# A two-layer graph network on one core: its start, the last rows of the first layer and a Newton step put in another order

## The chip, the core and the metric

The kernel runs on one core of a Trainium2 chip. A time is the device time of one execution in microseconds (us); the time of a kernel is the median of its runs. The kernel before took 985.37 us in the median of 3 runs (984.44 to 985.86).

## What is computed

The reference takes 4096 nodes with 256 features (x), an adjacency matrix of 4096 x 4096 and the weights of two layers. Cut to what matters:

```python
node_att = softmax(x @ node_w, axis=0)
h = x @ edge_w
e = where(adj > 0, h @ h.T, NEG_BIG)
support = x @ weight
y = layernorm(x + (adj * node_att * softmax(e, axis=1)) @ support + bias)
A = adj + eye(n)
d = sum(A, axis=0) ** -0.5
out = layernorm(y + tanh((d[:, None] * A * d[None, :]) @ y @ W.T + b))
```

## The kernel before, in words

The nodes are 32 blocks of 128 rows. Each float32 operand of a large product is split into a high and a low float16 half, and a product is made of three terms of halves (high by high, high by low, low by high) on TensorE. In the kernel ScalarE makes the high halves and VectorE the low halves. Everything is written out by hand: each engine has its own list of instructions in one fixed order, and semaphores join the lists. All DMAs are issued by SyncE (SP) in its order.

**Start.** x comes in 8 groups of 512 rows (`load_group`, line 249). For each group ScalarE writes the high half (`high_x`, line 648), VectorE the low half (`low_x`, line 898), and SP transposes both by DMA into `xT` (`transpose_group`, line 252; lines 254 and 257). TensorE then projects a group twice: `project_h` (line 394, matmuls of 512 columns at line 401, 12 for a group) gives the transposed h, and `project_support` (line 405, matmuls of 257 columns at line 419, 24 for a group in two halves) gives the support and, in the 257th column, the node logits. Groups 0 to 3 are projected to both in turn, groups 4 to 7 at first to h only. ScalarE and VectorE copy the results out of PSUM in halves (`high_h` and `low_h`, lines 655 and 904; `high_support` and `low_support`, lines 660 and 911). The weights are loaded once and split in the same way (lines 738, 739 and 925), W1 of the second layer at lines 290, 753 and 936, with its transposes at line 305. PSUM holds three pairs of banks E[0] to E[2] and one pair O2; h goes to E[0] and E[1] in turn.

**First layer.** A block's scores are 4 pieces of 1024 columns (`scores`, line 430; 12 matmuls a piece, line 447). For each piece ScalarE turns the adjacency into a penalty (`negate`, line 674) and into bytes (`to_bytes`, line 681), VectorE adds the penalty and takes the maximum (`mask_and_max`, line 942; the operation is at line 951) and checks the adjacency for values that are not numbers (`check`, line 885; line 894). `row_max` (line 956) joins the four maxima. ScalarE then takes the exponentials (`exps`, line 701) and the high parts (`high_part`, line 706), VectorE the low parts (`low_part`, line 961; line 963). SP transposes each piece of weights by DMA (`transpose_piece`, line 313; line 319), and TensorE multiplies them with the support (`product`, line 452; lines 460 and 462). TensorE is one block ahead with its scores: scores of block i + 1 come before the product of block i. After the scores of block 0 it makes the support of groups 4 to 7. VectorE's list in this stretch is at lines 1071 to 1105, ScalarE's at 736 to 793. The softmax over the nodes needs the maximum of all logits (line 1087), which GpSimd takes over the partitions with an all-reduce (line 616); VectorE waits for it (line 1088) ahead of the masks of block 1. GpSimd also scales W1 (line 620), adds the bias to x row block by row block (`add_bias`, line 588) and makes the first layer's reciprocal square roots (`rsqrt`, line 591). From block 2 on the blocks run in a loop.

**Between the layers.** The adjacency of two blocks at a time is stored as packed bytes (`store_pair`, line 273) and later read back transposed (`load_transposed`, line 343, and `load_transposed_half`, line 347). The last product has the column degrees in its midst (`degrees`, line 468).

**Second layer.** TensorE aggregates 8 groups of 4 blocks (`aggregate`, line 511; line 505) and applies W1 (`linear`, line 492). VectorE normalises each block; the last two blocks share one chain of small operations with three Newton steps (lines 1273 to 1277).

A second path for inputs on which the byte form does not hold follows behind; it is not taken here, and nothing of it is changed.

The order of the last transposes of the first layer on SP is this:

```python
load_transposed(0, pair_rows(0))
store_pair(NB - 1, pair_rows(NB // 2 - 1))
load_transposed_half(1, 0, at_half)
for w in range(W):
    transpose_piece(NB - 1, 1, w)
load_transposed_half(1, 1, at_loaded[1])
```

## Time and profile before

| what | value |
|---|---|
| runs, median | 985.37 us |
| the profiled execution | 984.99 us |
| its span (first to last instruction) | 983.2 us |
| TensorE busy | 954.8 us, 97% |
| VectorE busy | 745.1 us, 76% |
| ScalarE busy | 612.1 us, 62% |
| GpSimd busy | 176.0 us, 18% |
| mean busy share of the 16 DMA engines, 1 to 11 us | 0.96 |
| the same, 77 to 86 us | 1.04 |
| the same, 739 to 745 us | 0.00 |

All times within the execution are from the start of the span. The table gives sums; the order of the work is read from the timeline, where each entry has its start, its length, its engine and its line, and in brackets the idle time of the engine before it and what ended it. PE is TensorE's matmuls, DVE VectorE, ACT ScalarE, POOL GpSimd, SPq SyncE's queue that issues the DMAs. A share of DMA over 1 counts packets that overlap.

### The profile page before, as it was taken

What the parts mean: (1) busy time and instruction counts of PE and PEld (TensorE: products, weight loads), DVE (VectorE), ACT (ScalarE), POOL (GpSimd) and SP (SyncE); (2) the same over time, 40 slices, a digit from 0 to 9 for tenths busy, and PEclk for the clock granted to TensorE, in tenths of its full rate; (3) what the DMA queues carried; (4) which work ended last, traced back from release to release, by engine and by line L of the source; (5) the groups of instructions that cost most, each with busy time, mean ns of one, the idle gap of its engine ahead of it and who ended that gap; (6) DMA issues with size and microseconds to landing.
All of it is one profiled execution on the core that took longest, in us unless ns stands there. A gap on an engine that the chain in (4) does not pass through costs nothing.

```text
span 983.2 us, 17035 instructions
## 1 busy us (share of the span) xinstructions
PE 954.8 (97%) x5248; PEld 510.8 (52%) x5248; DVE 745.1 (76%) x1878; ACT 612.1 (62%) x762; POOL 176.0 (18%) x495
## 2 busy tenths in 40 slices
PE   5999999999999999999999999999989999999995
PEld 3554555555555555555555555555544544444474
DVE  4689889898888989789898898988973444455476
ACT  5578888788788887887887878878842000000010
POOL 1002142131431213223132221323120000000000
PEclk9999999999999999999999999999999999999998
DMA  9959999899988999889998899988891344423401
GB/s 237 237 137 245 199 269 237 203 244 208 255 234 197 243 204 256 235 199 242 207 247 227 217 241 206 241 221 243 181 205 24 76 105 99 89 54 87 102 23 35
DMA packets 372067, 182.13 MB, mean 185 GB/s; under 512 B 352576, under 2 KB 361792, under 8 KB 361792
## 3 DMA queue, kind: packets, MB, share of 16 engines
q1 hardware_dynamic: 372032, 181.70, 76.4%
q8 instruction: 18, 0.29, 0.1%
q14 instruction: 17, 0.14, 0.0%
HBM read 72.35 MB, written 20.97 MB: 95 GB/s over the span
## 4 chain that ended last, share of the span: by engine, by line
PE 84%; DVE 3%; SPq 2%; DMA 1%; issue 1%; ACT 0%; DVEq 0%
PE s_E L447 30%; PE s_O L460 20%; PE s_E L505 19%; PE s_O L462 10%; PE s_E L497 2%; PE s_E L548 2%; DMA s_PT<-s_M 1%; SPq L319 1%; SPq L344 1%; SPq L348 0%; DMA s_PT<-s_X 0%; DVE s_junk L894 0%; DVE s_M L963 0%; DVE s_nt L1023 0%; DVE s_colsum L976 0%
## 5 line engine op out<-in xcount | busy, mean ns | idle before, releaser
L447 PE MATMUL s_E<-s_hT,s_hI 128*128 128x512 f16 x1536 | 337.1, 379 | 3.2 <-DVE s_piecemax L951 2.1
L460 PE MATMUL s_O<-s_sup,s_PT 128*128 128x512 f16 x1024 | 336.2, 380 | 3.1 <-DMA s_PT<-s_X 3.1
L462 PE MATMUL s_O<-s_sup,s_PT 128*128 128x256 f16 x1024 | 279.9, 273 | 0.0
L447 PEld LDWEIGHTS s_E<-s_hT,s_hI 128*128 128x128 f16 x1536 | 149.9, 98 | 181.9 <-issue 2.9
L505 PE MATMUL s_E<-s_M,s_hT 128*128 128x512 fp8e4 x896 | 197.5, 379 | 0.0
L702 ACT ACTIVATE s_M<-s_M,s_negmax 128x1024 f32<-128x1024 f32 x128 | 145.5, 1137 | 51.7 <-DVE s_negmax L958 51.7
L460 PEld LDWEIGHTS s_O<-s_sup,s_PT 128*128 128x128 f16 x1024 | 100.5, 98 | 124.9 <-issue 5.0
L894 DVE SCALAR_TENSOR_TENSOR s_junk<-s_A 128x1024 f16<-128x1024 f32 x128 | 159.5, 1246 | 0.0
L951 DVE CUSTOM_DVE_ANT_0 s_M<-s_E,s_negs 128x1024 f32<-128x1024 f32 x128 | 156.4, 1222 | 0.3 <-issue 0.3
L712 ACT ACTIVATE s_M<-s_M 128x1024 f16<-128x1024 f32 x96 | 101.5, 1057 | 65.4 <-DVE s_M L963 58.0
L505 PEld LDWEIGHTS s_E<-s_M,s_hT 128*128 128x128 f16 x896 | 87.7, 98 | 100.5
L678 ACT ACTIVATE s_negs<-s_A 128x1024 bf16<-128x1024 f32 x128 | 127.2, 1041 | 0.8 <-DMA s_A<-in_adj_dram 0.8
L963 DVE SCALAR_TENSOR_TENSOR s_M<-s_M 128x1024 f16<-128x1024 f32 x96 | 122.0, 1271 | 4.6
L686 ACT ACTIVATE s_U<-s_A 128x2048 uint8<-128x2048 f32 x64 | 121.3, 1897 | 0.0
L826 ACT ACTIVATE s_A<-s_A 128x256 f32<-128x256 f32 x32 | 13.3, 417 | 160.3 <-DVE s_A L1202 160.3
L462 PEld LDWEIGHTS s_O<-s_sup,s_PT 128*128 128x128 f16 x1024 | 100.5, 98 | 15.1
L600 POOL TENSOR_TENSOR s_nt<-s_ny 128x1 f32<-128x1 f32 x96 | 19.2, 200 | 453.0 <-DVE s_ny L1007 448.0
L963 DVE SCALAR_TENSOR_TENSOR s_X<-s_M,s_X 128x1024 f16<-128x1024 f32 x32 | 39.2, 1225 | 60.7 <-ACT s_X L712 60.7
L1202 DVE SCALAR_TENSOR_TENSOR s_A<-s_E,s_dunscaled,s_b_sb 128x256 f32<-128x256 f32 x32 | 15.4, 483 | 90.9 <-PE s_E L497 90.5
L604 POOL TENSOR_TENSOR s_nt<-s_nt,s_consts 128x1 f32<-128x1 f32 x96 | 37.6, 392 | 7.7 <-POOL s_nt L602 0.3
L589 POOL TENSOR_TENSOR s_x<-s_x,s_b_sb 128x256 f32 (+1 forms) x32 | 38.5, 1204 | 1.3 <-issue 1.2
L976 DVE TENSOR_TENSOR s_colsum<-s_colsum,s_U 128x4096 uint16<-128x4096 uint16 x16 | 36.7, 2293 | 1.4
(129 smaller groups left out, 700.2 us busy)
## 6 DMA issues: line engine op xcount, KB each, us to landing
s_A<-in_adj_dram SPq DMA_DIRECT2D x64, 1024.0 KB, 5.2
adj<-s_U SPq DMA_DIRECT2D x16, 1024.0 KB, 5.0
s_x<-in_x_dram SPq DMA_DIRECT2D x8, 512.0 KB, 4.6
out_dram<-s_A SPq DMA_DIRECT2D x32, 128.0 KB, 1.7
s_PT<-s_M SPq DMA_TRANSPOSE x96, 4.5
s_PT<-s_X SPq DMA_TRANSPOSE x32, 4.4
s_M<-adj SPq DMA_TRANSPOSE x17, 7.1
s_PT<-in_L_gnn_edge_w_dram SPq DMA_DIRECT2D x1, 256.0 KB, 4.1
```

Source lines behind the costliest of these rows:

```text
L447: last = nc.tensor.matmul(E[w % NE][:, half * CH:(half + 1) * CH], hI[:, b, s, k, :], hT[:, m, k, col:col + CH], start=(n == 0), stop=(n = ...
L460: nc.tensor.matmul(O[b][:, :], PT[:, w, t * P:(t + 1) * P], sup[:, j, :], start=(j == 0), stop=False)
L462: last = nc.tensor.matmul(O[b][:, 0:D], PT[:, w, PC + t * P:PC + (t + 1) * P], sup[:, j, 0:D], start=False, stop=(j == NB - 1))
L505: last = nc.tensor.matmul(HB[b][k], G[:, jj, s * D + k * P:s * D + (k + 1) * P], AT8[:, 2 * b:2 * b + 2, jj * 2 * P:(jj + 1) * 2 * P], sta ...
L589: nc.gpsimd.tensor_tensor(rows(x1, i), rows(x1, i), b0_sb[:, :], ALU.add).then_inc(x_biased, 1)
L678: nc.scalar.activation(negs[:, w, :], A[:, w // HW, (w % HW) * PC:(w % HW + 1) * PC], ACT.Copy, bias=NEG_BIG, scale=-NEG_BIG).then_inc(neg ...
L686: nc.scalar.activation(U_lanes[:, h * HALF:(h + 1) * HALF, b], A[:, h, :], ACT.Copy, scale=BYTE_ONE).then_inc(u_ready, 1)
L702: nc.scalar.activation(M[:, b, w * PC:(w + 1) * PC], M[:, b, w * PC:(w + 1) * PC], ACT.Exp, bias=negmax[:, b:b + 1], scale=1.0, accum_out= ...
L712: nc.scalar.activation(HL[b][w][:, 0:PC], M[:, b, w * PC:(w + 1) * PC], ACT.Copy, scale=P_SCALE).then_inc(p_high, 1)
L894: nc.vector.scalar_tensor_tensor(out=junk[:, w % 2, :], in0=a, scalar=1.0, in1=a, op0=ALU.is_equal, op1=ALU.not_equal, accum_out=unequal[: ...
L951: nc.vector.tensor_tensor_reduce(out=M[:, b, w * PC:(w + 1) * PC], in0=E[w % NE], in1=negs[:, w, :], scale=1.0, scalar=-3.0e38, op0=ALU.ad ...
L963: nc.vector.scalar_tensor_tensor(out=HL[b][w][:, PC:2 * PC], in0=M[:, b, w * PC:(w + 1) * PC], scalar=P_SCALE, in1=HL[b][w][:, 0:PC], op0= ...
```

## The change

It has six parts.

1. The first group of x is loaded, split and transposed in two halves; w0 and the node weights come ahead of the edge weights and have a semaphore of their own. TensorE begins with 34 matmuls on a tile of zeros (into E[1]), then makes the first half of the support of group 0, then its h, then the other half.
2. The h projections of groups 6 and 7 go to O2 and E[2], and the first piece of the scores of block 0 comes ahead of them.
3. W1 is loaded behind the adjacency of block 0 and split later: its high half between the two byte conversions of block 0, its low half behind VectorE's fourth check. Its two transposes are issued behind the two refills of the adjacency.
4. The row maximum of block 0 comes ahead of the fourth check; the support copies of groups 4 and 5 come earlier in ScalarE's list.
5. On GpSimd the first four bias additions and the scaling of W1 come ahead of the two all-reduces of the node softmax.
6. The four transposed pieces of the last block are issued ahead of the first half of `load_transposed_half(1, ...)`, and in the Newton steps of the last two blocks three operations on both columns become two operations on each column.

The diff, cut to its core:

```diff
+        WARM = 34
+        h_pairs = [E[0], E[1]] * 3 + [O2[:, :], E[2]]
...
+            def transpose_first(half):
+                signal = xt_half if half == 0 else xt_loaded[0]
+                done, cols = half + 1, slice(half * CH, (half + 1) * CH)
+                sp.wait_ge(x_high, done)
+                sp.dma_start_transpose(xT[0][:, 0, 2 * half:2 * half + 2, :, :].rearrange("p r k n -> p (r k) n"),
+                                       xs[0][:, 0, cols]).then_inc(signal, 16)
+                sp.wait_ge(x_split, done)
+                sp.dma_start_transpose(xT[0][:, 1, 2 * half:2 * half + 2, :, :].rearrange("p r k n -> p (r k) n"),
+                                       xs[0][:, 1, cols]).then_inc(signal, 16)
...
-            load_group(0)
-            sp.dma_start(edge_sb, edge_w.rearrange("(k p) d -> p k d", p=P)).then_inc(w_loaded, 16)
-            sp.dma_start(w0n[:, :, 0:D], w0.rearrange("(k p) d -> p k d", p=P)).then_inc(w_loaded, 16)
-            sp.dma_start(w0n[:, :, D:D + 1], node_w.rearrange("(k p) d -> p k d", p=P),
-                         allow_slow_non_contiguous=True).then_inc(w_loaded, 16)
+            for r in range(0, GR, 2):
+                sp.dma_start(x1[:, r:r + 2, :], x_rows[:, r:r + 2, :]).then_inc(x_loaded[0] if r else x_half, 16)
+                if r == 0:
+                    sp.dma_start(w0n[:, :, D:D + 1], node_w.rearrange("(k p) d -> p k d", p=P),
+                                 allow_slow_non_contiguous=True).then_inc(w0_loaded, 16)
+            sp.dma_start(w0n[:, :, 0:D], w0.rearrange("(k p) d -> p k d", p=P)).then_inc(w0_loaded, 16)
+            sp.dma_start(edge_sb, edge_w.rearrange("(k p) d -> p k d", p=P)).then_inc(edge_loaded, 16)
             load_group(1)
-            transpose_group(0)
+            for half in range(2):
+                transpose_first(half)
             load_group(2)
             load_group(3)
             transpose_group(1)
             load_group(4)
-            sp.dma_start(w1_sb.rearrange("p (o d) -> p o d", d=D), w1.rearrange("(o p) d -> p o d", p=P)
-                         ).then_inc(w_loaded, 16)
...
             for h in range(2):
                 sp.dma_start(A[:, h, :], adj_halves[0, h]).then_inc(a_loaded[h], 16)
-            for s in range(2):
-                sp.wait_ge(w1_split, s + 1)
-                sp.dma_start_transpose(w16[:, s, :, :, :].rearrange("p o k n -> p (o k) n"), w1_halves[s]
-                                       ).then_inc(wt_loaded, 16)
+            sp.dma_start(w1_sb.rearrange("p (o d) -> p o d", d=D), w1.rearrange("(o p) d -> p o d", p=P)
+                         ).then_inc(w1_loaded, 16)
             for b, (dest, source) in enumerate(((b0_sb, b0), (b1_sb, b1))):
...
             for h in range(2):
                 refill_adj(0, h, adj_halves[1, h])
+            for s in range(2):
+                sp.wait_ge(w1_split, s + 1)
+                sp.dma_start_transpose(w16[:, s, :, :, :].rearrange("p o k n -> p (o k) n"), w1_halves[s]
+                                       ).then_inc(wt_loaded, 16)
...
-            load_transposed_half(1, 0, at_half)
             for w in range(W):
                 transpose_piece(NB - 1, 1, w)
+            load_transposed_half(1, 0, at_half)
             load_transposed_half(1, 1, at_loaded[1])
...
-                if g >= 2:
+                if g >= NG - 2:
+                    pe.wait_ge(sup_split, g + 1)
+                elif g >= 2:
                     pe.wait_ge(h_split, g - 1)
...
+            pe.wait_ge(warm_ready, 1)
+            for _ in range(WARM):
+                nc.tensor.matmul(E[1][:, 0:CH], junk[:, 0, 0:P], junk[:, 0, 0:CH], start=True, stop=True)
+            pe.wait_ge(w_split, 1)
+            pe.wait_ge(xt_half, 32)
+            project_support(0, range(1))
             pe.wait_ge(w_split, 2)
-            for g in range(NG // 2):
+            project_h(0)
+            project_support(0, range(1, 2))
+            for g in range(1, NG // 2):
                 project_h(g)
                 project_support(g)
-            for g in range(NG // 2, NG):
-                project_h(g)
...
-                        pe.wait_ge(h_split, (NG - 1, NG, NG, NG)[w])
-                        pe.wait_ge(sup_split, NG)
+                        pe.wait_ge(h_split, (NG - 3, NG - 2, NG, NG)[w])
...
-            scores(0, 0, first=True)
+            for g in range(NG // 2, NG - 2):
+                project_h(g)
+            scores(0, 0, range(1), first=True)
+            for g in range(NG - 2, NG):
+                project_h(g)
+            scores(0, 0, range(1, W), first=True)
...
+            pool.wait_ge(b_loaded[0], 16)
+            pool.wait_ge(b_loaded[1], 16)
+            pool.wait_ge(x_split, NG + 1)
+            add_bias(0)
+            add_bias(1)
+            add_bias(2)
+            add_bias(3)
+            pool.wait_ge(wt_loaded, 32)
+            nc.gpsimd.tensor_scalar(w16[:, 2, :, :, :].rearrange("p o k n -> p (o k n)"),
+                                    w16[:, 0, :, :, :].rearrange("p o k n -> p (o k n)"), 1.0 / HM_SCALE, None,
+                                    ALU.mult).then_inc(w1_scaled, 1)
             pool.wait_ge(node_dve, 1)
             nc.gpsimd.partition_all_reduce(small[:, 1:2], small[:, 0:1], P, RMAX).then_inc(node_pool, 1)
...
-            high_x(0)
-            act.wait_ge(w_loaded, 48)
+            for half in range(2):
+                act.wait_ge(x_loaded[0] if half else x_half, 16)
+                nc.scalar.activation(xs[0][:, 0, half * CH:(half + 1) * CH],
+                                     x1[:, 2 * half:2 * half + 2, :].rearrange("p r d -> p (r d)"),
+                                     ACT.Copy, scale=X_SCALE).then_inc(x_high, 1)
...
-            for h in range(2):
-                to_bytes(0, 0, h, first=True)
+            to_bytes(0, 0, 0, first=True)
+            act.wait_ge(w1_loaded, 16)
+            nc.scalar.activation(w1_halves[0], w1_sb, ACT.Copy, scale=W1_SCALE).then_inc(w1_split, 1)
+            to_bytes(0, 0, 1, first=True)
...
+            high_support(4)
             act.wait_ge(negmax_ready, 1)
             exps(0, 0, 0)
-            high_support(4)
             exps(0, 0, 1)
+            high_support(5)
             act.wait_ge(w1_split, 2)
             high_part(0, 0, 0, first=True)
-            high_support(5)
...
+            nc.vector.memset(junk[:, 0, 0:CH], 0.0).then_inc(warm_ready, 1)
...
             for w in range(W):
                 mask_and_max(0, 0, w, first=True)
+                if w == W - 1:
+                    row_max(0, 0)
                 check(0, w, first=True)
-            row_max(0, 0)
+                if w == W - 1:
+                    dve.wait_ge(w1_split, 1)
+                    nc.vector.scalar_tensor_tensor(out=w1_halves[1], in0=w1_sb, scalar=W1_SCALE, in1=w1_halves[0],
+                                                   op0=ALU.mult, op1=ALU.subtract, accum_out=w1_guard[:, :]
+                                                   ).then_inc(w1_split, 1)
...
             for _ in range(RSQRT_STEPS):
-                link(nc.vector.tensor_tensor(nt[:, :], ny[:, :], ny[:, :], ALU.mult))
-                link(nc.vector.tensor_tensor(nt[:, :], nt[:, :], nvh[:, :], ALU.mult))
-                link(nc.vector.scalar_tensor_tensor(out=ny[:, :], in0=nt[:, :], scalar=1.5, in1=ny[:, :],
-                                                    op0=ALU.add, op1=ALU.mult))
+                for b in range(2):
+                    mark(nc.vector.scalar_tensor_tensor(out=nt[:, b:b + 1], in0=ny[:, b:b + 1], scalar=nvh[:, b:b + 1],
+                                                        in1=ny[:, b:b + 1], op0=ALU.mult, op1=ALU.mult))
+                join()
+                for b in range(2):
+                    mark(nc.vector.scalar_tensor_tensor(out=ny[:, b:b + 1], in0=nt[:, b:b + 1], scalar=1.5,
+                                                        in1=ny[:, b:b + 1], op0=ALU.add, op1=ALU.mult))
+                join()
```

## Rows read from the trace of the kernel before

**Rows 1.** Timeline (start us, length us, engine, line), TensorE's first matmuls of 512 columns.

```profile
10.47 4.38 PE L401 MATMUL s_E<-s_M,s_X 128*128 128x512 f16 x12 [10.47 <-DMA s_M<-s_PT]
...
17.34 2.75 PE L401 MATMUL s_E<-s_M,s_X 128*128 128x512 f16 x12
```

**Rows 2.** Timeline, the seventh h projection and VectorE's first and fourth mask.

```profile
39.55 5.35 PE L401 MATMUL s_E<-s_M,s_X 128*128 128x512 f16 x24 [1.11 <-DMA s_M<-s_PT]
...
47.69 1.22 DVE L951 CUSTOM_DVE_ANT_0 s_M<-s_E,s_negs 128x1024 f32<-128x1024 f32 x1
...
55.44 1.23 DVE L951 CUSTOM_DVE_ANT_0 s_M<-s_E,s_negs 128x1024 f32<-128x1024 f32 x1
```

**Rows 3.** Timeline, 86 to 99 us: two entries of GpSimd, and TensorE's wait.

```profile
86.40 1.73 POOL L620 TENSOR_SCALAR s_w<-s_w 128x512 f16<-128x512 f16 x1 [8.97 <-issue]
...
88.21 4.06 POOL L589 TENSOR_TENSOR s_x<-s_x,s_b_sb 128x256 f32<-128x256 f32 x3
...
98.45 2.76 PE L447 MATMUL s_E<-s_hT,s_hI 128*128 128x512 f16 x12 [1.34 <-DVE s_piecemax L951]
```

**Rows 4.** Timeline, 707 to 717 us: SP's issues, the split of the last block's first piece, TensorE.

```profile
707.36 4.85 SPq L348 DMA_TRANSPOSE s_M<-adj  x1
...
708.23 1.23 DVE L963 SCALAR_TENSOR_TENSOR s_X<-s_M,s_X 128x1024 f16<-128x1024 f32 x1 [0.79 <-ACT s_X L712]
...
712.40 2.62 SPq L319 DMA_TRANSPOSE s_PT<-s_X  x1
...
716.78 0.46 PE L460 MATMUL s_O<-s_sup,s_PT 128*128 128x512 f16 x1 [3.12 <-DMA s_PT<-s_X]
```

**Rows 5.** Windows: stretch, its length, busy time by engine, granted clock, DMA share, GB/s.

```profile
717.00:720.00 3.00, 3.00 (x11) 1.51 (x10) 2.77 (x13) 0.00 (x0) 0.19 (x1) 0.50 1.14 213
```

**Rows 6.** Line 257, the transpose issued at 11.1 us alone: from issue to landing.

```profile
DMA to landing us min/median/max: 5.5/5.5/5.5
```

**Rows 7.** Timeline, VectorE from the first support copies to the masks of block 1.

```profile
59.74 0.69 DVE L915 SCALAR_TENSOR_TENSOR s_sup<-s_O,s_sup 128x512 f16<-128x512 f32 x1 [1.86 <-ACT s_sup L664]
...
62.72 0.69 DVE L915 SCALAR_TENSOR_TENSOR s_sup<-s_E,s_sup 128x512 f16<-128x512 f32 x1 [1.53 <-ACT s_sup L664]
...
73.83 0.18 DVE L1087 TENSOR_REDUCE s_small<-s_logits 128x1 f32<-128x32 f32 x1
...
74.81 1.23 DVE L951 CUSTOM_DVE_ANT_0 s_M<-s_E,s_negs 128x1024 f32<-128x1024 f32 x1
...
77.11 1.22 DVE L951 CUSTOM_DVE_ANT_0 s_M<-s_E,s_negs 128x1024 f32<-128x1024 f32 x1
```

**Rows 8.** Lines 894 (check) and 951 (mask): duration ns min/median/max, first and last start.

```profile
L894 DVE SCALAR_TENSOR_TENSOR s_junk<-s_A x128: 1210/1218/1754, 48.8 to 695.7; 128x1024 f16<-128x1024 f32 x128
...
L951 DVE CUSTOM_DVE_ANT_0 s_M<-s_E,s_negs x128: 1216/1224/1226, 47.7 to 703.4; 128x1024 f32<-128x1024 f32 x128
```

**Rows 9.** Line 616, GpSimd's first all-reduce: its change of the operation set.

```profile
L616 POOLq MODIFY_POOL_CONFIG  x2: 1/1/1, 15.2 to 15.3; - x2
```

**Rows 10.** Waits of GpSimd: who waited for whom, us in total, times, longest.

```profile
POOL s_ident L582 <- issue: 10.2, 1, 10.2
...
POOL s_guard L641 <- DVE s_guard L1191: 6.1, 1, 6.1
```

**Rows 11.** Line 319, the transposed pieces: time from issue to landing.

```profile
DMA to landing us min/median/max: 4.2/4.4/6.3
```

**Rows 12.** Line 348, the two half transposes of the stored adjacency: issue to landing.

```profile
DMA to landing us min/median/max: 7.2/7.3/7.4
```

**Rows 13.** Timeline, VectorE's last chain: two independent operations, the nine Newton operations' ends.

```profile
977.26 0.17 DVE L1268 TENSOR_SCALAR s_nv<-s_meanvar 128x2 f32<-128x2 f32 x1
977.34 0.16 DVE L1269 TENSOR_SCALAR s_nvh<-s_meanvar 128x2 f32<-128x2 f32 x1
...
977.74 0.16 DVE L1274 TENSOR_TENSOR s_nt<-s_ny 128x2 f32<-128x2 f32 x1
...
979.31 0.16 DVE L1276 SCALAR_TENSOR_TENSOR s_ny<-s_nt,s_ny 128x2 f32<-128x2 f32 x1
```

More of the change, by code:

```diff
@@ L400, in project_h, with project_support @@
                     for n, (k, s, t) in enumerate(terms):
-                        last = nc.tensor.matmul(E[g % 2][:, m * CH:(m + 1) * CH], edge16[:, s, k, m * P:(m + 1) * P],
+                        last = nc.tensor.matmul(h_pairs[g][:, m * CH:(m + 1) * CH], edge16[:, s, k, m * P:(m + 1) * P],
                                                 xT[g][:, t, :, k, :], start=(n == 0), stop=(n == len(terms) - 1))
                 last.then_inc(h_ready, 1)
-            def project_support(g):
-                for half in range(2):
+            def project_support(g, halves=range(2)):
+                for half in halves:
                     m = 2 * g + half
@@ L421, in project_support, with scores @@
                     last.then_inc(sup_ready, 1)
+            pe.wait_ge(warm_ready, 1)
[4 more added lines that the diff above has]
+            project_support(0, range(1))
             pe.wait_ge(w_split, 2)
-            for g in range(NG // 2):
+            project_h(0)
+            project_support(0, range(1, 2))
+            for g in range(1, NG // 2):
                 project_h(g)
                 project_support(g)
-            for g in range(NG // 2, NG):
-                project_h(g)
-            def scores(i, b, first=False, second=False):
+            def scores(i, b, pieces=range(W), first=False, second=False):
                 pe.wait_ge(hi_staged, i + 1)
@@ L434, in scores @@
                     pe.wait_ge(e_masked, W * i)
-                for w in range(W):
+                for w in pieces:
                     if first:
-                        pe.wait_ge(h_split, (NG - 1, NG, NG, NG)[w])
-                        pe.wait_ge(sup_split, NG)
+                        pe.wait_ge(h_split, (NG - 3, NG - 2, NG, NG)[w])
                     if second:
@@ L649, in high_x @@
                 act.wait_ge(x_loaded[g], 16)
+                if g == NX:
+                    act.wait_ge(xt_half, 32)
                 if g >= NX:
@@ L906, in low_h @@
                 nc.vector.scalar_tensor_tensor(
-                    out=hT[:, 1, :, g * CH:(g + 1) * CH], in0=E[g % 2].rearrange("p (k n) -> p k n", k=KD),
+                    out=hT[:, 1, :, g * CH:(g + 1) * CH], in0=h_pairs[g].rearrange("p (k n) -> p k n", k=KD),
                     scalar=1.0 / (X_SCALE * EDGE_SCALE), in1=hT[:, 0, :, g * CH:(g + 1) * CH],
@@ L920, in low_support @@
                                             1.0 / (X_SCALE * W0_SCALE), None, ALU.mult).then_inc(sup_split, 1)
-            low_x(0)
-            for n, (halves, whole, scale) in enumerate(((edge16, edge_sb, EDGE_SCALE), (w0n16, w0n, W0_SCALE))):
+            nc.vector.memset(junk[:, 0, 0:CH], 0.0).then_inc(warm_ready, 1)
+            for half in range(2):
+                cols = slice(half * CH, (half + 1) * CH)
+                dve.wait_ge(x_high, half + 1)
+                nc.vector.scalar_tensor_tensor(
+                    out=xs[0][:, 1, cols], in0=x1[:, 2 * half:2 * half + 2, :].rearrange("p r d -> p (r d)"),
+                    scalar=X_SCALE, in1=xs[0][:, 0, cols], op0=ALU.mult, op1=ALU.subtract).then_inc(x_split, 1)
+            for n, (halves, whole, scale) in enumerate(((w0n16, w0n, W0_SCALE), (edge16, edge_sb, EDGE_SCALE))):
                 dve.wait_ge(w_high, n + 1)
```

36 lines of the change are left out of this document (13 added, 23 removed).

## The prediction

> **What bounds the kernel now.** I read first who waited for whom on TensorE, because nearly every stretch of this kernel is a row of back-to-back matmuls; then the order of instructions around each place where that row breaks. TensorE waits in few places. Its first matmul comes at 10.47 us, and the first twelve of 512 columns take 4.38 us where the next twelve take 2.75 [rows 1]: the pace is that of the lower clock level (1.2 GHz) before it is that of the upper (2.4 GHz). It then waits 1.11 us for transposes of x ahead of the seventh h projection [rows 2], 1.34 us for VectorE's first mask in the scores of the third block [rows 3], and 3.12 us for the first transposed piece of the last block [rows 4]. After that stall the granted clock stands at 0.50 for 717 to 720 us [rows 5]; after the one of 1.34 us it did not fall, as the next twelve matmuls took 2.76 us. Between these places TensorE is continuous, so what is gained ahead of the block loop reaches the end, and so does what is gained between the loop and the aggregation. The reader is to see a few breaks, not an average.
>
> **The change part by part.**
>
> *Start.* The halves of x, the early weights and the 34 matmuls on zeros let TensorE reach its first real matmul earlier and at the upper level. Twelve at 0.216 us and 0.16 for the last one's end make the 2.75, and eight at 0.43 with four at 0.216 the 4.4 [rows 1]; so 8 zero matmuls at 0.43 and 26 at 0.216 take 9.0 us; from about 1.2 us (the zeroed tile needs no load) they end at 10.2. Group 0 then needs 5.2 us, so the second h projection could start at 15.4. But its transposed x landed at 11.1 + 5.5 = 16.6 us [rows 6]. The queue carries the same bytes ahead of it after the change (x groups 0 to 3, both weights, two groups of transposes), only in another order, so I leave that landing at 16.5. TensorE stood there until 17.34, so this is a gain of 0.8 us, not the 5 that the first matmul suggests. Bounds: 0, if the four half transposes hold the queue up, and 1.0, because later groups land only about that much ahead. Taking W1's load out of this queue (a quarter of a MB) gives later groups the 0.8 us that they need to keep up.
>
> *Scores before the last two h projections.* One piece of scores, twelve matmuls (2.6 us), now covers the 1.11 us. VectorE gains little by it: the last h projection ends 2.6 us further down the order, ScalarE converts the adjacency only after its copy, and the first mask starts at about 47.9 us (now 47.69 [rows 2]).
>
> *VectorE's chain to the second block.* Four mask and check pairs are now paced by TensorE: 7.75 us from the first mask to the fourth. Free of it a pair takes 2.30 us [rows 7], so three take 6.9: 0.85 less. Against this go four bias additions of GpSimd, which move from 88.21 us (three of them, 4.06 us [rows 3]) to about 49 us, when the biases have landed. Beside POOL work the check goes from 1.22 to at most 1.75 us, while the mask never exceeds 1.23 in 128 [rows 8]; two checks at 0.55 cost 1.1. The fourth mask so ends at about 57.1, now 56.6. From there to the node maximum VectorE idles 1.86 + 1.53 us for support copies [rows 7]. Copying the first support group ahead of the exponentials, and the next ahead of the high part, leaves about 1.0 of that; W1's low half, 0.7 us, moves into it. 73.83 becomes 72.7: a gain of 1.1.
>
> *GpSimd's order.* Six operations and three DMA waits now stand ahead of the node all-reduce. W1's transposes are issued behind two refills of the adjacency on SP, whose second waits for the fourth check (58.4 us); they land at about 64.5, and the scaling (1.73 us [rows 3]) ends near 66. Only then can GpSimd change its operation set for the all-reduce. Now this starts at 15.2 us [rows 9] and is hidden. After the change it must fit between 66 and 73. Rows give up to 10.2 us and 8.97 us for the two changes that stood alone, and at most 6.1 for the one before line 641, where VectorE was the last [rows 3, 10]; the table's DMA shares are 0.96 and 1.04 beside the first two and 0.00 beside the third. I take 7.5, between them as DMA is part busy there, and so a delay of 0.4. Bounds: 0 and 3. The Trainium skill (GPSIMD Engine Reference, 2.1 Instruction dispatch) puts such a load of code at about 6 us; by that the delay would be 0 and the sum 0.4 better.
>
> *The bias additions gone from 88 us.* There they and the scaling stretch four checks or low parts by 0.55 and 0.43: 2.1 us on a VectorE chain that has no idle time from 74.66 to TensorE's stall of 1.34 at 98.45. With them gone that stall goes: 1.3 gained. Together 1.1 - 0.4 + 1.3 = 2.0 when the loop begins. What is late next is the first mask of the second block, for which TensorE waits about 2 us.
>
> *End of the loop.* Now a half transpose of the stored adjacency is issued at 707.36 and holds SP until 712.21; the last block's first piece is issued at 712.40, though VectorE has split it at 709.4 [rows 4]. It lands 4.2 us later [rows 11]. Issued first, it lands no sooner than 709.5 + 4.2 = 713.7 and no later than the half transpose did, 707.36 + 7.2 = 714.6 [rows 12], which stood behind the same store. TensorE is free at 713.68 and now starts at 716.78. I take 714.2: 2.6 us. The lower clock level goes too, as the wait is then under the 1.3 us after which the clock stayed up: 3.8 us at half pace (716.78 to 720.6) are 1.9. What is late next is the moved half transpose, the first the aggregation needs. It goes out behind the fourth piece (split at 716.4), near 718.5, and with 7.2 to 7.4 us lands at 725.7 to 725.9. TensorE gets there at 725.4, so 0.4 goes back. Together 4.1; bounds 5.0 (no stall) and 2.5.
>
> *Newton steps at the tail.* Nine chained operations, from 977.74 to 979.31 one each 0.196 us [rows 13], become twelve in six linked pairs. Two independent ones follow at 0.08 us [rows 13], so a pair takes 0.28 and six take 1.7, against 1.76; those with two pointer scalars are longer, and I take a loss of 0.1, between a gain of 0.1 and a loss of 0.6. The Trainium skill (VectorE: DVE Perf Modes, Rules for kernel authors) speaks against this edit: in a chain the count of operations matters, not the semaphores. By it twelve at 0.196 would lose 0.6.
>
> Sum: 2.0 + 4.1 - 0.1 = 6.0 us. The profiled execution took 984.99 us (span 983.2 and 1.8 around it), 0.4 under the median of 985.37. From the first I get 979.0, from the second 979.4, and I give 979.4, as runs are compared by medians.
>
> **The rivals.**
>
> *The operation set comes late (0.2).* If the change takes the 9.0 us of [rows 3], the all-reduce can start at 75, 2 us late. TensorE, which reaches the fourth piece of the second block's scores at 73.5, then waits about 3.6 us, longer than the 3.1 after which the clock fell, and loses 1.9 more. The loop then begins 1.5 us later than now, not 2.0 earlier, but the loop's end still pays: 983.0. For it: both changes beside DMA traffic took 9 to 10 us. Against: the one of this very operation took at most 6.1.
>
> *The same, and slower than before (0.06).* This decides from an all-reduce that starts later than about 77.5 us: 4.4 us past need, and with 1.9 for the clock it eats 2.0 + 4.1. That takes W1's transposes landing 2 us later and the full 10.2: 66.5 + 1.73 + 10.2 = 78.4, and near 986.3 us; each microsecond beyond costs one. Nothing else waits on it earlier, so no other part would show it.
>
> *The aggregation waits for its half transpose (0.1).* If it is issued near 720, the wait is 2 us or more, the lower level comes back, and the loop's end gives about 0.4: 983.1. For it: the 7.4 us of the same form behind the same pieces. Against: DMA bytes ahead of it are fewer.
>
> *The zero matmuls hold TensorE up (0.04).* At 0.43 us throughout they take 14.5 us, and real work then starts at the lower level: the second h projection begins near 22.6, 5.3 us late, of which later waits absorb about 1.7: 983.1. Nothing in the trace shows how soon TensorE can start, nor what zeros do.
>
> **How the numbers follow.** The main case, 977 to 981.5, has 0.6; in its better half nothing waits for the operation set and the piece lands at 713.7. About 0.2% (2.0 us) is what a measurement of this kernel can tell from no change. Main is faster; the three rivals near 983 stand on the edge, 0.2 of their 0.34 faster and 0.13 the same; the slower rival is slower. So 0.81 faster, 0.13 same, 0.06 slower. The range for 8 in 10 goes from 976.8 (the bounds of loop and start together) to 983.3, which takes in the edge cases.
>
> **What would show it.** Right: the second h projection of TensorE at about 16.5 us and no wait before the seventh; GpSimd's all-reduce within 0.3 us of VectorE's node maximum near 72.7; no wait at the fourth piece of the third block's scores; checks at 1.22 us around 90 us; in the last block no wait over 1 us and granted clock 1.00; the Newton steps within 0.2 us of 1.76. Wrong: an idle GpSimd ended by "issue" ahead of the all-reduce, a granted clock of 0.50 anywhere after 16 us, or a wait of TensorE for the stored adjacency's transpose.

## The result and the profile after

The changed kernel takes 982.73 us in the median of 12 runs (980.05 to 984.25), the kernel before 985.4 us beside it: a ratio of 0.9974, 95% interval [0.9967, 0.9982]. It is faster by 2.7 us; 6.0 were forecast (979.4 us, range 976.8 to 983.3). Its runs lie 4.2 us apart, those of the kernel before 2. The profiled execution took 981.51 us (span 979.7), at the low end.

Who waited for whom on TensorE (engine, tile and line, what it waited for, us in total, times, longest), after:

```profile
PE s_E L473 <- DVE s_piecemax L991: 2.1, 1, 2.1
PE s_E L423 <- DMA s_M<-s_PT: 1.9, 1, 1.9
...
PE s_O L486 <- DMA s_PT<-s_M: 0.9, 2, 0.8
PE s_O L486 <- DMA s_PT<-s_X: 0.8, 1, 0.8
```

The stalls of 1.11 us [rows 2], 1.34 us [rows 3] and 3.12 us [rows 4] are gone. Others have grown or are new: 2.1 us for a mask of the second block, and 1.9 us for transposed x at the start. TensorE's timeline at the start:

```profile
10.33 1.49 PE L441 MATMUL s_O<-s_PT,s_M 128*128 128x257 f16 x12
11.65 2.75 PE L423 MATMUL s_E<-s_M,s_X 128*128 128x512 f16 x12
14.24 1.49 PE L441 MATMUL s_E<-s_PT,s_M 128*128 128x257 f16 x12
17.62 0.60 PE L423 MATMUL s_E<-s_M,s_X 128*128 128x512 f16 x2 [1.88 <-DMA s_M<-s_PT]
```

The first entry is the first real work, behind the zeros. It runs at the upper pace (2.75 us for the first twelve of 512 columns, as the second twelve of [rows 1]), and then TensorE waits. The second h projection begins at 17.62 us, before the change at 17.34. GpSimd's and VectorE's timelines around the node maximum:

```profile
66.97 1.54 POOL L654 TENSOR_SCALAR s_w<-s_w 128x512 f16<-128x512 f16 x1 [11.56 <-DMA s_w<-s_y]
74.52 0.38 POOL L658 PARTITION_ALL_REDUCE s_small<-s_small  x1 [6.01 <-issue]
```

```profile
73.32 0.18 DVE L1133 TENSOR_REDUCE s_small<-s_logits 128x1 f32<-128x32 f32 x1
74.94 0.15 DVE L1135 TENSOR_SCALAR s_small<-s_small 128x1 f32<-128x1 f32 x1 [1.43 <-POOL s_small L658]
```

The maximum comes at 73.3 (73.83 [rows 7]), but the all-reduce starts only at 74.5: "issue" ends 6.01 us behind the scaling of W1, which itself ends at 68.5. The Trainium skill (GPSIMD Engine Reference, 2.1 Instruction dispatch) puts such a load of code at about 6 us; the trace agrees with 6.01 us. The last block of the first layer, TensorE (rows before each wait left out):

```profile
712.14 0.27 PE L488 MATMUL s_O<-s_sup,s_PT 128*128 128x256 f16 x1
713.24 0.38 PE L486 MATMUL s_O<-s_sup,s_PT 128*128 128x512 f16 x1 [0.82 <-DMA s_PT<-s_X]
...
716.17 0.39 PE L486 MATMUL s_O<-s_sup,s_PT 128*128 128x512 f16 x1 [0.18 <-DMA s_PT<-s_M]
...
723.10 0.39 PE L486 MATMUL s_O<-s_sup,s_PT 128*128 128x512 f16 x1 [0.75 <-DMA s_PT<-s_M]
...
726.12 1.24 PE L536 MATMUL s_E<-s_M,s_hT 128*128 128x512 fp8e4 x5 [0.25 <-DVE s_hT L1213]
```

Instead of one wait of 3.12 us with half a clock behind it there are four small ones, and the granted clock stays at 1.00. I call the time from the start of the last matmul of the last block but one (712.14) to the first of the aggregation (726.12) **the end stretch**: 13.98 us, before the change 16.27, from its lines:

```profile
713.38 0.27 PE L462 MATMUL s_O<-s_sup,s_PT 128*128 128x256 f16 x1
...
729.65 1.67 PE L505 MATMUL s_E<-s_M,s_hT 128*128 128x512 fp8e4 x7
```

So 1.24 us were gained ahead of it and 2.29 in it, where 2.0 and 4.1 were forecast.

### The profile page after: what moved, and what is told of

Its sections match the earlier page's. It is cut to its first block, busy times and chain, and to the rows that moved or that the text cites. A ratio compares the mean times of both kernels' runs of the same rounds, so it can differ in the third digit from the quotient of the medians.

```text
span 979.7 us, 17112 instructions
## 1 busy us (share of the span) xinstructions
PE 961.1 (98%) x5282; PEld 512.8 (52%) x5282; DVE 743.1 (76%) x1883; ACT 612.2 (62%) x763; POOL 177.3 (18%) x495
## 4 chain that ended last, share of the span: by engine, by line
PE 91%; DVE 3%; SPq 1%; DMA 1%; issue 1%; ACT 1%; DVEq 0%; POOL 0%; ACTq 0%
PE s_E L473 33%; PE s_O L486 21%; PE s_E L536 19%; PE s_O L488 11%; PE s_E L528 2%; PE s_E L579 2%; PE s_E L423 1%; PE s_E L441 1%; DMA s_M<-s_negs 1%; DMA s_PT<-s_M 0%; PE s_O L441 0%; SPq L274 0%; DVE s_junk L932 0%; DMA s_x<-in_x_dram 0%; SPq L339 0%
## 5 line engine op out<-in xcount | busy, mean ns | idle before, releaser
L932 DVE SCALAR_TENSOR_TENSOR s_junk<-s_A 128x1024 f16<-128x1024 f32 x128 | 157.5, 1231 | 0.0
L635 POOL TENSOR_TENSOR s_nt<-s_nt,s_consts 128x1 f32<-128x1 f32 x96 | 41.9, 436 | 7.7 <-POOL s_nt L633 0.3
```

The lines of the kernel that those rows point to most:

```text
L635: nc.gpsimd.tensor_tensor(t, t, consts15[:, 0:1], ALU.add).then_inc(newton, 1)
L932: nc.vector.scalar_tensor_tensor(out=junk[:, w % 2, :], in0=a, scalar=1.0, in1=a, op0=ALU.is_equal, op1=ALU.not_equal, accum_out=unequal[: ...
```

## The experiments

Each kernel was timed in 5 rounds against the kernel before, in four sets: c1 to e3 beside 985.38 us, e4 to e9 beside 985.19, e10 to e5 beside 985.06 and e15 to e18 beside 984.84. The ratio is not the quotient of the two medians; where a kernel's runs lie far apart the two differ, by up to 0.0008.

| run | kernel | median, us | ratio to before |
|---|---|---|---|
| c1 | changed, again | 983.35 | 0.9971 [0.9960, 0.9982] |
| e1 | half transpose first again | 985.56 | 1.0002 [0.9992, 1.0012] |
| e2 | all-reduces ahead of the scaling | 980.77 | 0.9952 [0.9939, 0.9965] |
| e3 | group 0 transposed whole | 982.11 | 0.9973 [0.9962, 0.9984] |
| e4 | e2 without zeros | 979.30 | 0.9941 [0.9927, 0.9954] |
| e7 | before, pieces first alone | 981.97 | 0.9967 [0.9955, 0.9979] |
| e8 | e2 and e3, Newton steps of before | 980.23 | 0.9949 [0.9936, 0.9963] |
| e9 | e8 without zeros | 979.26 | 0.9939 [0.9925, 0.9952] |
| e10 | e2, zeros of one column | 980.26 | 0.9950 [0.9937, 0.9964] |
| e13 | before, zeros alone | 985.46 | 1.0006 [0.9997, 1.0015] |
| e14 | changed, without zeros | 979.16 | 0.9940 [0.9926, 0.9953] |
| e5 | e14, GpSimd's order of before | 980.71 | 0.9954 [0.9940, 0.9967] |
| e15 | changed, 34 of one column | 982.59 | 0.9975 [0.9966, 0.9985] |
| e16 | changed, 128 of one column | 980.20 | 0.9952 [0.9939, 0.9966] |
| e17 | changed, 94 of one column more | 980.22 | 0.9953 [0.9940, 0.9967] |
| e18 | e14, Newton steps of before | 979.14 | 0.9949 [0.9935, 0.9963] |

**The changed kernel again (c1).**

> The changed kernel once more, beside which the other three of this set are read. Theory (the gain is 1.2 us ahead of the loop and 2.5 us at its end, as in the profiled execution): a median of 981.5 to 983.0, and again a spread of 3 to 4 us between its runs where the kernel before has 2. Rival (the first set of runs was unlucky and the forecast holds): a median of 980 or less.

983.35 us is a little above the theory's range, and with runs from 979.97 to 984.4 us the wide spread is there again. This time the profile caught a long run (span 982.5). Busy time of the engines in two stretches, the granted clock third from the end:

```profile
76.00:78.00 2.00, 1.18 (x6) 0.55 (x7) 2.00 (x6) 2.00 (x5) 0.39 (x1) 0.95 1.23 217
78.00:80.00 2.00, 2.00 (x6) 0.72 (x5) 2.00 (x3) 2.00 (x3) 0.00 (x0) 0.50 0.89 336
```

The wait for the mask took 2.49 us here, and behind it the granted clock stood at 0.50, the level of 1.2 GHz, as it did after the stall of 3.12 us in [rows 5]. Of the five profiled executions with this late all-reduce (after, c1, e1, e3, e15; waits of 2.1 to 2.5 us) four show that fall and one, the profile after, does not. The three of them with the same start (c1, e1, e15) begin the end stretch at 713.82 to 714.18 us, the profile after at 712.14.

**The half transpose first again (e1).**

```diff
+            load_transposed_half(1, 0, at_half)
             for w in range(W):
                 transpose_piece(NB - 1, 1, w)
-            load_transposed_half(1, 0, at_half)
```

> Only the half transpose of the stored adjacency goes back ahead of the last block's four pieces; all else stays changed. Theory (this part is worth 2.5 us, because what is left of the stall, later pieces and the moved transpose, 2.0 us of waits, stays): slower than the changed kernel by 2 to 3 us, a wait of TensorE of 3.5 to 4.5 us for the last block's first piece, granted clock 0.50 for some 3 us behind it, and no wait at the last block's fourth piece. Rival (the forecast's 4.1 us): slower by 3.5 us or more.

2.2 us slower than c1, with a wait of 3.9 us for the first piece and a clock of 0.72 in 718 to 724 us. **The same edit alone on the kernel before (e7):**

> The kernel before with one edit of the change alone: the last block's four pieces ahead of the half transpose. Theory (this part is worth 2.5 us): 982.4 to 983.4, no granted clock under 1.00 at 716 to 724 us, a wait of under 1.3 us for the first piece and waits of 0.2 to 1.5 us behind it. Rival (4.1 us, as forecast): 981.5 or less.

3.2 us faster than before, between the two theories, with waits of 0.6 and 0.9 us left. Why one edit is worth 3.2 us alone and 2.2 inside the change is taken up below, at the instruction loads.

**All-reduces first (e2).** The scaling, and the wait for W1's transposes, go behind the two all-reduces:

```diff
-            pool.wait_ge(wt_loaded, 32)
-            nc.gpsimd.tensor_scalar(w16[:, 2, :, :, :].rearrange("p o k n -> p (o k n)"),
...
             nc.gpsimd.partition_all_reduce(small[:, 4:5], small[:, 3:4], P, RADD).then_inc(node_pool, 1)
+            pool.wait_ge(wt_loaded, 32)
+            nc.gpsimd.tensor_scalar(w16[:, 2, :, :, :].rearrange("p o k n -> p (o k n)"),
...
```

> GpSimd keeps its four bias additions early, but the two all-reduces come ahead of the wait for W1's transposes and of the scaling of W1. Theory (the all-reduce started 0.8 us late because the operation set could be loaded only behind the scaling): the all-reduce starts within 0.3 us of VectorE's node maximum, TensorE's wait at the fourth piece of the second block's scores falls from 2.1 to 1.0 to 1.5 us, and the median is 0.5 to 1.0 us lower than the changed kernel's, with a smaller spread if the clock fell behind that wait in some runs. Rival (the scaling now lies beside VectorE's masks at 75 to 85 us and costs there what the early all-reduce gives): no wait there, but a new one for a mask near 98 us, and the median within 0.3 us.

The mechanism held (all-reduce at 74.05 behind a maximum at 73.73, wait 1.3 us, clock 1.00), and the size was too small: 2.6 us less than c1, spread 1.5 us. So the late all-reduce costs more than its 0.8 us of delay, and the fall of the clock behind it, shown at c1, is the likely rest. The scaling, now at 85.7 us, cost nothing that shows.

**Group 0 transposed whole (e3).**

```diff
-            for half in range(2):
-                transpose_first(half)
+            transpose_group(0)
...
-            pe.wait_ge(xt_half, 32)
+            pe.wait_ge(xt_loaded[0], 32)
```

> x's first group is still loaded in halves and scaled in halves, but transposed whole: two transposes instead of four, and the first support projection waits for all of group 0. Theory (SP takes 1.25 us to issue a transpose whatever its size, so that two more of them hold back the loads of groups 2 and 3 and the transposes of group 1): first support projection 0.5 to 1.5 us later than 10.3, but the second h projection at 16.4 to 17.0 instead of 17.6, and the first mask earlier by about as much; the median 0.3 to 0.8 us lower. Rival (the bytes ahead in the queue set the landing, not the issues): the second h projection stays at 17.4 or later, and the median within 0.3 us or higher.

TensorE's timeline of it:

```profile
11.33 1.49 PE L429 MATMUL s_O<-s_PT,s_M 128*128 128x257 f16 x12
...
16.59 0.60 PE L411 MATMUL s_E<-s_M,s_X 128*128 128x512 f16 x2
```

The second h projection comes 1.0 us earlier, just where the forecast had it. The median is 1.2 us lower than that of c1, but the ratios (0.9973 and 0.9971) and the means of the runs (982.65 and 982.72 us) are alike, so a gain in the whole is not shown; the late all-reduce is there too. The transposes of group 0 held SP for 1.25 to 1.35 us at either size, so the four of the halves cost 5.1 us of SP, and all that stands behind them in the queue goes out later.

**Three edits together, with and without zeros (e8, e9), and e2 without zeros (e4).** The first adds e3's edit and the Newton operations of before to e2; the other two have

```diff
-        WARM = 34
+        WARM = 0
```

> The changed kernel with three edits together: all-reduces ahead of the scaling, group 0 transposed whole, and the Newton steps at the tail as in the kernel before. Theory (the three terms add: 1.0 to 1.4 us at the start against the run with the all-reduces first, whose median was 980.77, and 0.2 at the tail): 979.0 to 979.9, the second h projection at 16.4 to 17.0 us, node maximum near 72, TensorE's wait at the fourth piece of the second block's scores 1.0 to 1.6 us with granted clock 1.00 behind it, nine Newton operations in 1.8 us. Rival (an earlier start only lengthens that wait or the ones at the loop's end): 980.3 or more.

> The same three edits, without the 34 matmuls on zeros. Theory (with the landing of group 1 at 16.5 there is no slack left to cover the slower pace): the second h projection at 17.5 to 18.5 us, and 0.8 to 1.8 us above the run with the zeros. Rival (the zeros do nothing here either): within 0.3 us of it.

> The kernel of the run with the all-reduces first (median 980.77), without the 34 matmuls on zeros. Theory (the second h projection waits 1.8 us for the transposes of group 1 whatever TensorE did before, and this covers the slower pace of its first real matmuls): first support projection at 9.7 to 10.8 us with matmuls at the lower pace, the second h projection at 17.6 to 18.4, and the median within 0.5 us of 980.8. Rival (the zeros are what makes the start pay): the second h projection later than 19, and the median 1 us or more higher.

All three missed. The edits did not add: e8 gained 0.5 us on e2, and its second h projection came at 18.01, as one of the two transposes held SP for 2.11 us. And the zeros, expected to gain 0.8 to 1.8 us or to be neutral, cost: without them both kernels are faster, by 1.0 and 1.5 us. In e4 the first twelve real matmuls take 2.74 us in place of 1.49, the lower pace, and still the second h projection starts at 17.77 us against 17.98 with zeros: with them TensorE waits there 1.76 us for the transposes, without them it is busy until then. Most of the gain is in the end stretch: 12.83 us against 14.90.

**Where the zeros cost.** The profile lists the DMA queues of a stretch (queue, packets, MB, share) and the rate in 40 equal slices. A queue q8 named "instruction" loads 0.02 MB now and then. In the stretch from 692 to 697 us of the changed kernel:

```profile
GB/s 49 10 10 213 281 287 289 289 281 289 270 264 236 104 94 57 195 236 395 258 135 84 14 0 0 0 8 8 10 8 10 8 86 293 291 293 289 289 287 291
...
q8 instruction: 1, 0.02, 1.3%
```

For ten slices, 1.2 us from 694.75, the rate lies at 0 to 14 GB/s, and then transposes run at some 290 again. These are the pieces of the last block but one. The load itself is a single packet: it begins near 694.2 and takes 1.0 us (1.3% of 16 engines in 5 us). What moves in the gap behind it is small packets of the transposes' own queue, 26 of them from 695.2 to 696.0 at 8 to 9 GB/s. That looks as if the load had held up one of the 16 DMA engines and the rest of the transpose waited for that one's share; no run tests it. In every kernel with 34 matmuls on zeros the loads lie at 692 to 697 and, in those with the pieces first, at 717 to 721 us; in those without zeros at 699 to 703 and, with the pieces first, 720 to 723. This also fits the edit's greater worth in e7 than in e1: with the load at 701 us the end stretch of e7 is 13.05 us, 3.2 less than before, and with it at 696 that of c1 is 14.74, 2.3 less than that of e1. Three runs ask whether it is the count of matmuls that moves them: e10 (34 matmuls of one column, the edit shown at e15 below), e13 and e14 (`WARM = 0` alone).

> The all-reduces first, and the 34 matmuls on zeros cut to one column each: the same count of instructions for TensorE, with no work in them, so that the first real matmuls run at the lower pace as without zeros. (With 34 of 512 columns this kernel took 980.77, with none 979.30.) Theory A (the zeros cost time by the count of TensorE's instructions: its later loads of instructions move to 692 to 698 us and delay the transposes there and behind): instruction loads in the trace at 692 to 698 and 716 to 719 us, 13.5 to 14.7 us from TensorE's last matmul of the last block but one to the aggregation, median 980.2 to 981.2. Theory B (they cost it by their work or by the clock at the start): instruction loads may lie anywhere, 12.5 to 13.0 us to the aggregation, median 979.0 to 979.7.

Theory A held: 34 matmuls that do next to nothing bring loads at 692 and 717 us, an end stretch of 13.6 us and 980.26 us, 1.0 more than e4. e13 puts the zeros into the kernel before:

```diff
+            pe.wait_ge(warm_ready, 1)
+            for _ in range(34):
+                nc.tensor.matmul(E[1][:, 0:CH], junk[:, 0, 0:P], junk[:, 0, 0:CH], start=True, stop=True)
             pe.wait_ge(w_split, 2)
...
+            nc.vector.memset(junk[:, 0, 0:CH], 0.0).then_inc(warm_ready, 1)
```

> The kernel before with the zeroed tile and the 34 matmuls of 512 columns alone, ahead of its first h projection. Theory (the second h projection waits for its transposes until 17.3 us with or without them, so nothing is gained at the start, and the moved instruction loads make the last block's transposes later): 985.2 to 986.5, the second h projection at 17.0 to 17.6, instruction loads at 692 to 698 us instead of 702 to 704. Rival (they gain what a start at the upper pace is worth): 984.4 or less.

As the theory has it: on the kernel before they gain nothing (985.46), the second h projection comes at 16.88, a little earlier than expected, the load moves from 702 to 695 us, and the end stretch grows from 16.27 to 16.77.

> The changed kernel without the 34 matmuls on zeros, nothing else edited. Theory (they cost 1.0 to 1.5 us here too; the late all-reduce stays): 981.0 to 982.2, a wait of 2.0 to 2.6 us at the fourth piece of the second block's scores with the granted clock at 0.50 behind it in some runs. Rival (they cost only where the all-reduces come first): 982.5 or more.

Both missed: 979.16 us. The wait that I took for a separate cost went with the zeros. GpSimd's timeline of it:

```profile
65.31 1.54 POOL L654 TENSOR_SCALAR s_w<-s_w 128x512 f16<-128x512 f16 x1 [10.26 <-DMA s_w<-s_y]
73.27 0.38 POOL L658 PARTITION_ALL_REDUCE s_small<-s_small  x1 [6.42 <-DVE s_small L1133]
```

The scaling starts 1.7 us earlier, GpSimd has its code in time and waits for VectorE. W1's transposes are why. The changed kernel, 59 to 66.5 us, q8 and the issues with their median landing in us:

```profile
q8 instruction: 1, 0.02, 1.0%
...
s_w<-s_y SPq DMA_TRANSPOSE x2, 6.4
```

The same stretch without zeros, all its queues:

```profile
q1 hardware_dynamic: 1232, 1.31, 66.5%
issues: line engine op xcount, KB each, median us to landing
...
s_w<-s_y SPq DMA_TRANSPOSE x2, 5.1
```

With the load beside them the two transposes land 6.4 us after issue, without it 5.1; the load then comes at 67 us, when they are done. The two ends of this kernel's last block on TensorE:

```profile
710.89 0.27 PE L488 MATMUL s_O<-s_sup,s_PT 128*128 128x256 f16 x1
711.75 0.38 PE L486 MATMUL s_O<-s_sup,s_PT 128*128 128x512 f16 x1 [0.58 <-DMA s_PT<-s_X]
...
723.75 1.46 PE L536 MATMUL s_E<-s_M,s_hT 128*128 128x512 fp8e4 x6 [0.64 <-DVE s_hT L1213]
```

The end stretch is 12.86 us, and there is no wait for the fourth piece: the load at 720 us comes behind it, while that at 718 of the changed kernel falls on it (0.75 us). Over all profiled executions with the pieces first the end stretch is 13.6 to 14.9 us in the seven with a load at 692 to 697, and 12.7 to 13.1 in the eight with it at 699 to 702; the two groups do not touch.

**Count or work (e15, e16, e17).** One line each:

```diff
-                nc.tensor.matmul(E[1][:, 0:CH], junk[:, 0, 0:P], junk[:, 0, 0:CH], start=True, stop=True)
+                nc.tensor.matmul(E[1][:, 0:1], junk[:, 0, 0:P], junk[:, 0, 0:1], start=True, stop=True)
```

with a count of 34 (e15) and 128 (e16); e17 keeps the 34 of 512 columns and puts 94 of one column ahead.

> The changed kernel, its 34 matmuls on zeros cut from 512 columns to one: same count, no work. Theory (the count is the cost, since it places TensorE's instruction loads at 40, 63 to 65 and 692 to 698 us): W1's transposes land 6.0 to 7.0 us after issue, the all-reduce starts 0.5 us or more after the node maximum, 13.5 us or more from TensorE's last matmul of the last block but one to the aggregation, median 981.3 to 983.5. Rival (the cost is their work, the warm start itself): 979.0 to 980.0, like the kernel without them (979.16).

> The changed kernel with 128 matmuls of one column in place of the 34 of 512. In the trace TensorE's loads of instructions lie 235 to 261 recorded instructions apart (matmuls and weight loads) in three stretches of the kernel without zeros, 252 on the mean, so that 128 matmuls, 256 instructions with their weight loads, move all loads on by about one whole place. Theory: loads again at 47 to 50, 66 to 69, 699 to 702 and 719 to 723 us as without zeros, W1's transposes land after 4.8 to 5.6 us, and a median of 979.0 to 980.0, though there are almost four times as many matmuls as in the run of 34. Rival (each further instruction costs, wherever the loads fall): 982 or more.

> The changed kernel with its 34 matmuls of 512 columns on zeros, and 94 of one column ahead of them: the whole warm start, and the count of 128. Theory (the count alone costs, the warm start itself neither costs nor gains): loads as in the run of 128, median 979.0 to 980.2. Rival (the warm start costs as well): 981.3 or more.

GpSimd's all-reduce in e15, then in e16, and the two ends of the last block of e16 on TensorE:

```profile
74.86 0.38 POOL L658 PARTITION_ALL_REDUCE s_small<-s_small  x1 [6.08 <-issue]
...
74.89 0.38 POOL L658 PARTITION_ALL_REDUCE s_small<-s_small  x1 [6.46 <-DVE s_small L1133]
...
712.51 0.27 PE L488 MATMUL s_O<-s_sup,s_PT 128*128 128x256 f16 x1
...
725.23 1.03 PE L536 MATMUL s_E<-s_M,s_hT 128*128 128x512 fp8e4 x4
```

34 matmuls of one column are as slow as the changed kernel (982.59, spread 4.2 us, W1's transposes 6.4 us, all-reduce 1.1 us behind the end of the maximum, clock 0.50 behind the wait). 128 of the same bring 980.20: loads at 49, 69, 701 and 720 us, W1's transposes 5.1 us, the all-reduce waiting for VectorE, an end stretch of 12.7 us. So almost four times the matmuls cost 2.4 us less. e17 does the same with the whole warm start (980.22). Both lie 0.2 us or less above the expected range: the 94 matmuls hold the zeros of e17 until 13.55 us, and in e16 the first transposes landed at 11.2 instead of 10.1, for which I have no cause.

**GpSimd's order (e5) and the Newton steps (e18), both without zeros.** e5 takes back the part of the change at GpSimd's list, in the order all-reduces, scaling, `add_bias` 0 to 2, a `rsqrt`, `add_bias(3)`; e18 the part at the Newton steps:

```diff
-                for b in range(2):
-                    mark(nc.vector.scalar_tensor_tensor(out=nt[:, b:b + 1], in0=ny[:, b:b + 1], scalar=nvh[:, b:b + 1],
...
+                link(nc.vector.tensor_tensor(nt[:, :], ny[:, :], ny[:, :], ALU.mult))
...
```

> The changed kernel without zeros and with GpSimd's order as before: all-reduces, scaling, three bias additions, a step of the row loop, the fourth. Theory (the bias additions at 82 to 95 us stretch VectorE's checks there, and the first mask of the third block comes late): a wait of TensorE of 0.8 to 1.4 us for a mask near 97 us that the run with early additions (979.30) does not have, and 980.0 to 980.8. Rival (the additions there cost nothing because later waits absorb it): 979.0 to 979.6.

It takes 1.5 us more than e14, with the wait that the change had removed:

```profile
97.43 0.82 PE L473 MATMUL s_E<-s_hT,s_hI 128*128 128x512 f16 x3 [1.34 <-DVE s_piecemax L991]
```

> The changed kernel without matmuls on zeros and with the nine chained Newton operations of the kernel before. Theory (the pairs cost 0.18 us in the trace of the changed kernel): 978.8 to 979.2, nine operations of 0.16 us in 1.76 us between the seed and the last of them. Rival (the pairs pay for themselves): 979.3 or more.

979.14 us, in the range, but no different from e14 in the median: 0.2 us is too little to tell so. In the trace the nine operations take 1.77 us (971.99 to 973.76), the six pairs of the changed kernel 1.95 (974.13 to 976.08):

```profile
974.13 0.35 DVE L1321 SCALAR_TENSOR_TENSOR s_nt<-s_ny,s_nvh 128x1 f32<-128x1 f32 x2
974.52 0.23 DVE L1325 SCALAR_TENSOR_TENSOR s_ny<-s_nt,s_ny 128x1 f32<-128x1 f32 x2
```

## Why the prediction was wrong

The step that failed is one in the part *Start*: the 34 matmuls on zeros were priced by their time on an idle TensorE, and nothing else was asked of them. As instructions they move every later load of TensorE's instructions. That cost 3.6 to 4.2 us by the medians (982.73 and 983.35 against 979.16). In the profiles of the changed kernel 1.3 us (after) and 3.3 us (c1) of it lie ahead of the end stretch, and 1.1 and 1.9 in it. Without the zeros the change gains 5.9 us, and 6.0 were forecast for all of it; but that is partly luck, as two terms missed in opposite ways: in the profile of e14 2.5 us were gained ahead of the end stretch (2.0 forecast) and 3.4 in it (4.1 forecast).

A second step failed beside it: the forecast took a wait of about 2 us for the first mask of the second block and put no price on the clock behind it, though its rows leave open what a wait between 1.34 and 3.12 us does. After waits of 2.1 to 2.5 us the clock fell to 0.50 in four of five profiles; the 1.2 us of the kernel without zeros left it at 1.00. Point by point:

- *Start.* The zeros ended at 10.37 as forecast (10.2), and the upper pace was there. The landing of group 1 "at 16.5" was wrong: only the bytes in the queue were counted, not SP's 1.25 us for each of two further transposes (the bound "0, if the four half transposes hold the queue up" is what came). e3 put it at 16.59. Without zeros the start is as late (17.55), so in the changed kernel the 0.8 us was not earned, and the warm start bought nothing. The 0.8 us is no term of the sum of 6.0; it enters it only through the time of the first mask.
- *VectorE's chain.* The first mask came at 49.4, not 47.9, behind the later h projections. The checks beside the bias additions took 1.28 us, not 1.75, which gave part of it back: the node maximum came at 73.3 (72.95 without zeros), 72.7 forecast.
- *GpSimd's order.* The rival "the operation set comes late", given 0.2, is what four of the five profiles show, with its fall of the clock, and its 983.0 us is near the medians; but not for its reason. The load took 6.0 us, less than the 7.5 taken; W1's transposes landed near 66.9 instead of 64.5, and 1.3 us of that goes with an instruction load beside them (6.4 us to land, not 5.1). Without it the delay is nil.
- *The stall at 98 us* went, as forecast, and e5 brings it back (1.34 us).
- *End of the loop.* The mechanism was right, the term too large: 4.1 forecast, 2.3 in the profile after. Of the 1.8 missing, 1.1 is the end stretch's difference to e14 (12.86). There the first piece's wait fell by 2.5 (2.6 forecast), and the aggregation waits 0.64 us, for VectorE and not for the half transpose (0.4 forecast); with 3.4 gained in all, that leaves 1.5 for the clock, where 1.9 was taken.
- *Newton.* A loss of 0.18 us, 0.1 forecast. By the Trainium skill (VectorE: DVE Perf Modes, Rules for kernel authors) the count of operations matters in a chain, and the estimate from it was a loss of 0.6. The trace is much nearer to the sum by rows: the second of a pair starts under 0.2 us behind the first.

The spread of the changed kernel is in part the clock: whether a wait of 2.1 to 2.5 us is followed by the lower level differs from profile to profile, and the mean clock of the twelve runs goes from 0.994 to 0.997. Runs at 0.997 still lie 2.8 us apart, and what makes that up was not found. That the load of instructions is what halts the transposes is read from the two standing together where a load falls on them; shown by experiment is that the count of matmuls decides, and that their work does not.

## What to carry to other kernels

An instruction on an idle engine need not be free: here it moved that engine's instruction loads, and where one fell beside a transfer that something waits for, the transfer was late. So look, in the profile's list of queues, for where such loads lie before and after an edit that changes an engine's count, and try a second count before an edit is judged by its median. A warm start is worth what the first wait behind it leaves: here that wait was for a DMA, and nothing was left.

## What the runs showed of the hardware

- A load of 0.02 MB of instructions is one packet of about 1.0 us. Where it falls on transposes (694.2, 718.6 us of the changed kernel), a gap goes with it in which the core moves 0 to 14 GB/s, for 1.2 us at the first (some 290 behind it).
- In e14 thirteen stretches from one load to the next, up to 960 us and outside the loops, hold 215 to 297 recorded matmuls and weight loads, 256 on the mean (the expectation of e16 has 235 to 261, from three stretches); the 128 matmuls of e16 and e17 with their weight loads, 256 instructions, bring one load more to the whole execution (19 for 18) and put the later ones back at nearly the same work.
- SP was held 1.25 to 1.35 us by a transpose of group 0 of 512 columns (changed kernel) as by one of 1024 (e3), but 2.11 us by one of 1024 in e8, and 2.62 us by the piece of [rows 4].
- GpSimd's change to the all-reduce's operation set took 6.01 to 6.36 us in the four profiles where "issue" ended it (after, c1, e3, e15), with DMA traffic beside it. The change back to the scaling took 7.89 us (e4) to 9.09 us (e9), 8.97 in [rows 3], and the one at the kernel's start up to 10.2 us [rows 10].
